# B's diagonals of a Mamba scan: stored value by value into a zeroed DRAM image and loaded back, instead of built by three engines

### What does this kernel compute?

```python
x = x + 0.5 * ffn(layernorm(x), ...)           # mixture of experts, 64 experts, top 3
x = x + mamba(layernorm(x), ...)
x = x + 0.5 * ffn(layernorm(x), ...)

def mamba(x, W_in, conv_w, conv_b, W_x, W_dt, b_dt, A_log, D, W_out):   # x: 16 x 256 x 128
    raw, gate = split(x @ W_in)                # 256 channels each
    h = silu(conv1d(raw, conv_w) + conv_b)     # causal, 4 taps
    ts, Bmat, C = split(h @ W_x, [64, 80])     # 64, 16 and 16 columns
    dt = softplus(ts @ W_dt + b_dt)
    dA = exp(dt[..., None] * -exp(A_log))      # 16 states per channel
    dBu = dt[..., None] * Bmat[:, :, None, :] * h[..., None]
    state[t] = dA[t] * state[t-1] + dBu[t]     # the scan
    y = (sum over states of state * C + h * D) * silu(gate)
    return y @ W_out
```

### What was edited?

From chunk 1 on no engine builds diagonals. A DRAM image of 128 x 4096 values is set to zero once, at the end of the first expert layer. For each chunk eight transfers write B's values, one value of 4 bytes at a time, onto the diagonal places of the image; the places are the same for all chunks, so the zeros between them stay. One transfer then loads the 2 MB image into `dB`. Chunk 0 is built as before. The transposes of B and the copies to `BT` go away for the other chunks. The load is issued on SyncE's queue behind the load of C and ahead of the dt rows; the store is issued behind C's store and ahead of dt's.

```diff
+        b_dram = nc.dram_tensor("b_dram", [P * 4096 + 64], FP).ap()
+        b_rows = b_dram[0:P * 4096].rearrange("(p x) -> p x", x=4096)
+        b_diagonal = [b_dram[64 * 4096 * b:64 * 4096 * b + 64 * 4097].rearrange("(s x) -> s x", x=4097)[:, 0:4096]
+                      .rearrange("s (k n t) -> k n s t", k=4, n=NS)[:, :, :, 0] for b in range(2)]
...
+            if f == 0:
+                e.dma_start(b_rows.rearrange("p (r c) -> p r c", c=128),
+                            zeros[:, :].unsqueeze(1).broadcast_to([P, 32, 128])).then_inc(M("b_zeroed"), 16)
             e.wait_ge(*S.at("y_psum", PAIRS))
...
+            def store_diagonals(f):
+                wait(e, "b_zeroed", 16)
+                wait(e, "b_loaded", 16 * (f - 1))
+                for bb in range(2):
+                    for k in range(4):
+                        e.dma_start(b_diagonal[bb][k], bc[0:NS, :].rearrange("n (k b s) -> n b k s", k=4, b=2)[:, bb, k],
+                                    allow_slow_non_contiguous=True).then_inc(M("b_stored"), 16)
+
+            def load_diagonals(b):
+                wait(e, "b_stored", 16 * 8 * b)
+                wait(e, "dbu", STEPS * (b - 1))
+                e.dma_start(dB[b % 2].rearrange("p k n s -> p (k n s)"), b_rows)\
+                    .then_inc(M("b_loaded"), 16)
...
                     if b > 0:
+                        load_diagonals(b)
                         load_rows(b, 0)
...
+                    if f > 0:
+                        store_diagonals(f)
                     for h in range(C2):
                         wait(e, "dt", 2 * f + h + 1)
                         e.dma_start(dt_dram[f, h], DT[:, h, :]).then_inc(M(f"dt_stored{h}"), 16)
...
                 if n == 0:
-                    wait(e, "diag", 2 * q + 2)
-                    wait(e, "diag_pool", q + 2)
-                    wait(e, "diag_act", q)
+                    wait(e, "diag", 2)
+                    wait(e, "diag_pool", 2)
+                    wait(e, "b_loaded", 16 * q)
                     wait(e, "dtuT", 2 * q + 2)
...
-                wait(e, "bt_psum", b)
+                wait(e, "bt_psum", min(1, b))
                 wait(e, "c_stored", 32 * b)
+                wait(e, "b_stored", 16 * 8 * (b - 1))
...
-                    if n in (0, 1, 7, 10) and back:
-                        n0 = 4 * (0, 1, 7, 10).index(n)
-                        diagonal(b, n0, n0 + 4)
...
-                    if n - (3 if q == 0 else 0) in (0, 1) and back:
-                        diagonal(b, n - (3 if q == 0 else 0))
```

More of the change, by code:

```diff
@@ L877, in b_transposes @@
                 wait(e, "bc", b + 1)
[L878 to L881, removed]
                 for k in range(4):
@@ L933, in skip @@
                 if h == 0:
-                    wait(e, "BT", min(NQ, q + 2))
-                    if q >= 1:
-                        wait(e, "diag", 2 * min(NQ, q + 2))
+                    wait(e, "BT", 1)
                     wait(e, "y", 2 * q - 1)
@@ L1005, in mamba_tensor @@
             dt_proj(1, 1)
-            b_transposes(1)
             dbu(0)
@@ L1060, in mamba_tensor @@
                             dt_proj(f, 0)
[L1061 to L1065, removed]
+                    if n == 13 and run:
+                        sum_states(q, 1, 0, 1)
                     if n == 14 and front:
@@ L1136, in bt_copy @@
                 wait(e, "bt_psum", b + 1)
-                wait(e, "diag", 2 * b)
-                wait(e, "diag_pool", b and b + 1)
-                wait(e, "diag_act", b - 1)
                 nc.scalar.activation(BT[:, :, :], ps[:, 4, 0:4 * NS].rearrange("p (k n) -> p k n", k=4), ACT.Copy)\
@@ L1151, in x_copy @@
                     .then_inc(M("x"), 1)
[L1153 to L1159, removed]
             def decays(st):
@@ L1204, in mamba_scalar @@
             softplus_rest(1, 1)
-            bt_copy(1)
             decays(2)
@@ L1240, in mamba_scalar @@
                         softplus_rest(f, 0)
-                    if n == 13 and front:
-                        bt_copy(f)
                     if n == 14 and front:
@@ L1265, in diagonal @@
             def diagonal(b, k):
-                wait(e, "bt_psum", b + 1)
                 wait(e, "BT", b + 1)
-                column = BT[:, k, :] if b < 2 else ps[:, 4, NS * k:NS * k + NS]
-                wait(e, "dbu", STEPS * (b - 1))
+                column = BT[:, k, :]
                 nc.vector.tensor_tensor(dB[b % 2][:, k], fold64[:, :].unsqueeze(1).broadcast_to([P, NS, 64]),
@@ L1407, in mamba_pool @@
                         dtu(q + 1, n)
[L1408 to L1412, removed]
+                    if n == 9 and q == -1:
+                        e.wait_ge(*F[0].at("sum", 8))
+                        diagonal(0, 3)
+                        diagonal(0, 2)
                     if 0 <= STEPS * q + n < STEPS * NQ - 1:
```

### What did one profiled run look like?

One profiled execution on the slowest core, in us unless ns is written; L12 is line 12 of the kernel. 1 busy time (PEld: TensorE's weight loads), 2 busy tenths in 40 slices (PEclk: granted clock), 3 DMA queues, 4 the chain that ended last, 5 costly groups with the idle time before them and its releaser, 6 DMA issues.

```text
span 785.4 us, 27833 instructions
## 1 busy us (share of the span) xinstructions
PE 661.6 (84%) x11802; PEld 394.6 (50%) x11802; DVE 591.7 (75%) x1006; ACT 446.5 (57%) x927; POOL 477.3 (61%) x308
## 2 busy tenths in 40 slices
PE   6538999999977989899999989898987169999857
PEld 2524655566654545454544545454546045555547
DVE  7993444443699999999999999999999944435425
ACT  2401554452789889889897989877614004444420
POOL 3004665540148998989899998999950035555520
PEclk8858999999999899999999999999998579999979
DMA  8997999727283250525225250522019978997438
GB/s 272 399 332 216 342 324 303 230 84 275 93 207 81 59 137 21 134 45 137 58 72 123 58 136 13 132 57 58 4 30 393 357 208 311 315 327 248 152 129 315
DMA packets 87061, 141.07 MB, mean 180 GB/s; under 512 B 9443, under 2 KB 34669, under 8 KB 85664
## 3 DMA queue, kind: packets, MB, share of 16 engines
q1 hardware_dynamic: 82528, 126.99, 52.6%
q0 software_dynamic: 4416, 12.39, 4.3%
HBM read 112.02 MB, written 27.57 MB: 178 GB/s over the span
## 4 chain that ended last, share of the span: by engine, by line
PE 58%; DVE 21%; ACT 6%; issue 5%; DMA 4%; another core or an unknown queue 3%; SPq 1%; POOL 0%; DVEq 0%; ACTq 0%; POOLq 0%
PE ps L925 13%; DVE BIG L1303 9%; PE ps L574 7%; PE ps L547 7%; PE ps L949 5%; PE ps L557 4%; PE ps L601 3%; DMA BIG<-y_dram 2%; PE ps L869 2%; PE ps L971 2%; PE ps L894 2%; PE ps L942 2%; ACT BIG L1173 2%; PE ps L537 2%
## 5 line engine op out<-in xcount | busy, mean ns | idle before, releaser
L1385 POOL TENSOR_TENSOR BIG<-BIG,R 128x1024 f32<-128x1024 f32 x127 | 299.7, 2388 | 26.1 <-DVE BIG L1303 25.9
L1303 DVE TENSOR_TENSOR_SCAN BIG<-BIG,ps 128x1024 f32<-128x1024 f32 x128 | 285.7, 2271 | 5.9 <-PE ps L925 4.8
L925 PE MATMUL ps<-BIG,stack 64*32 64x128 f32 x8192 | 151.7, 277 | 30.7 <-DVE BIG L1303 26.8
L925 PEld LDWEIGHTS ps<-BIG,stack 64*32 64x32 f32 x8192 | 116.1, 107 | 109.2 <-DVE BIG L1303 76.7
L771 POOL DMA_INDIRECT R<-xn_dram,tok_idx x64 | 65.1, 1018 | 90.7 <-DVE row_idx L704 70.9
L782 POOL DMA_INDIRECT y_dram<-BIG,row_idx x64 | 64.6, 1010 | 80.6 <-DVE BIG L728 34.9
L1173 ACT ACTIVATE BIG<-R,An 128x510 f32<-128x510 f32 x128 | 84.3, 710 | 5.9 <-DVE BIG L1303 5.8
L1173 ACT ACTIVATE BIG<-BIG,An 128x510 f32<-128x510 f32 x128 | 83.8, 709 | 0.2
L728 DVE COPY BIG<-ps 128x128 f32<-128x128 f32 x64 | 18.4, 288 | 86.1 <-remote 53.0
L413 ACT ACTIVATE BIG<-ps 128x128 f32<-128x128 f32 x64 | 16.9, 265 | 112.0 <-PE ps L537 75.1
L419 ACT ACTIVATE BIG<-BIG 128x512 f32<-128x512 f32 x64 | 40.2, 628 | 70.8 <-DVE BIG L720 62.0
(11 more groups left out here) (185 smaller groups left out, 957.2 us busy)
## 6 DMA issues: line engine op xcount, KB each, us to landing
BIG<-in_L_ffn_w SPq DMA_DIRECT2D x120, 512.0 KB
y_dram<-zeros SPq DMA_DIRECT2D x6, 2048.0 KB
BIG<-y_dram SPq DMA_DIRECT2D x18, 512.0 KB, 8.9
BIG<-dt_dram SPq DMA_DIRECT2D x32, 256.0 KB, 4.8
R<-c_dram SPq DMA_DIRECT2D x32, 256.0 KB, 4.6
R<-dt_dram SPq DMA_DIRECT2D x32, 256.0 KB, 4.8
xn_dram<-R POOLq DMA_DIRECT2D x2, 2048.0 KB, 11.0
dt_dram<-state_more SPq DMA_DIRECT2D x16, 256.0 KB, 2.1
```

Source lines behind the costliest of these rows:

```text
L925: last = nc.tensor.matmul(ps[CW * slot:CW * slot + CW, 2 * (st % 2) + b, :] .rearrange("p (g k s) -> p k g s", g=2, k=4)[:, k], dT[q % 2][ ...
L1303: nc.vector.tensor_tensor_scan(state[st % 3], dA[:, st % 6].rearrange("p b g t -> p (b g t)"), ps[:, u:u + 2, :].rearrange("p b n -> p (b ...
L1385: nc.gpsimd.tensor_tensor(prod[st % RP], state[st % 3].rearrange("p (b g t) -> p b g t", b=2, g=2), Cf[q % 2][:, 2 * gp:2 * gp + 2].rearra ...
```

### How long did it take before?

| | |
|---|---|
| measured time | 772.18 us (770.76 to 776.74, 3 runs) |
| span of the profiled execution | 785.4 us |
| VectorE, TensorE, GpSimd, ScalarE busy over the span | 75%, 84%, 61%, 57% |
| 386 to 429 us (within the scan stage): VectorE busy | 42.23 of 43 us |
| the same stretch: TensorE, GpSimd, ScalarE busy | 39.36, 40.08, 38.70 us |
| the same stretch: mean busy share of the 16 DMA engines | 0.37, 90 GB/s |
| VectorE's scan, all 128 of them | 285.7 us busy, 5.9 us of waits before them |

### What was expected?

The prediction took VectorE to bound the scan stage: 16.8 us of diagonals removed, cut to 13 us of gain by TensorE's waits, with the added DMA traffic just fitting. It forecast 760 us, range 753 to 820.

### Did it help?

Change in run time: +3.9%.

| | before | after |
|---|---|---|
| measured time | 771.47 us (769.01 to 776.74, 4 runs) | 803.49 us (798.69 to 806.67, 4 runs) |
| ratio | | 1.0387, 95% interval 1.0348 to 1.0426 |
| from the first scan's start to the last one's | 348.4 us | 373.6 us |
| VectorE busy within the scan stage | 341.09 of 350.40 us | 326.98 of 375.90 us |
| DMA bytes, packets | 141.07 MB, 87061 | 158.08 MB, 150421 |

A forecast was written before the change was run, and what follows sets the result against it.

The forecast's parts named there:

- VectorE bounds the scan stage, and two diagonals of 1.20 us go from seven chunks: Scan stage: VectorE sets the time of each 44.8 us chunk; dropping two diagonals in seven chunks frees 16.8 us.
- TensorE, busy 39.4 of 43 us, stays just under the new period, and 13 us are gained: Scan stage: TensorE fits the new chunk period of 42.4 us but may give some waits back, leaving 13 us of gain.
- The store takes 15 to 31 us, at 30 to 60 ns for each 4-byte packet: Added store of 8192 values per chunk: 512 packets for each of 16 DMA engines, 15 to 31 us, likeliest 20.
- The load takes 6 us: Added load of 2.1 MB per chunk: some 6 us at about 350 GB/s.
- The DMA engines have just room: 42 us of 42.4: Per chunk: store, load and 16 us of earlier transfers sum to 42 us, just fitting 42.4 if little is idle.
- the 405 us forecast as the limit: SyncE's queue: the store begins near 360 us, later loads must follow before about 405 us, leaving about 28 us for it.
- the way to the slower side that the prediction named: Store in each chunk: 4-byte writes of 80 ns or more make it 41 us; slower by over 1% had chance 0.38.
- seven chunks of 63 us: Scan stage at 80 ns a write: DMA engines need about 63 us a chunk, so the kernel ends near 890 us.
- those of 53 us: Scan stage at 60 ns a write: the prediction put the kernel's end at about 810 us.

### Why was the prediction wrong?

The prediction was 760 us, 12 us faster. Measured were 803.49 us, 32 us slower (ratio 1.0387, 1.0348 to 1.0426).

**The main cause of the outcome** is the added DMA traffic, above all the 2 MB load per chunk at the place where it was put, right among other loads. While the 16 DMA engines are full, TensorE's instructions come late: it stands still in the middle of a step, its clock drops to half behind a long stop, and the scan waits for dBu. With only loads of 512 bytes per partition and the stores made once, the kernel took 775.71 us; with the full loads put back it took 799.14 us, with the stores put back instead 788.82 us, with both 803.49 us. Between 245 and 560 us, in the scan stage, TensorE's stops "for issue" ahead of the dBu products went from 1.7 to 19.6 us. Where the 2 MB went is of no matter: copied from DRAM to DRAM, with the stores made once, they gave 798.80 us. That what comes late is the instructions is shown by the traces. With the full loads and the stores made once, a step of 64 products without a wait in it broke off after 28. For the 8 us from 380 us no instruction packet moved, where there is one every 5 us otherwise; the next one ended at 389.4 us, and TensorE went on at 390.81 us. And the stops have a fixed place: all 58 stops of TensorE's products for issue of 1 us or more, in seven kernels with the change or a part of it, begin a whole number of 256 recorded instructions behind each other. That is the block which one instruction packet brings: TensorE ran 254 recorded instructions in the mean from one packet to the next in the kernel before, and 255 in the kernel after. The kernel before has no such stop. Their sum goes roughly with the time: 3.8 us of them at 775.71 us, 12.4 at 788.82, 13.6 at 790.57 (the load moved, see below), and 19.4 to 23.1 in the kernels of 796.26 to 803.49 us. The Trainium skill, "Runtime: NRT & Kernel Launch", section "Instruction fetch mechanics", says that a sequencer refills its instructions in blocks of 16 KiB over a DMA queue of its own. The trace agrees, with 17 packets for 0.28 MB on queue q8. The page calls the cost of such a refill "mostly hidden"; here the traces differ, with the 3.35 us stop, and the measurement decides.

Point by point:

- *VectorE bounds the scan stage, and two diagonals of 1.20 us go from seven chunks.* Right in what was removed: VectorE was busy 326.98 us in the stage instead of 341.09, 14 us less where 16.8 were counted.
- *TensorE, busy 39.4 of 43 us, stays just under the new period, and 13 us are gained.* This step failed on its own. With the diagonals off the engines and nearly none of the new transfers, the stage shrank by 3 us and the time was 775.71 us beside 774.09 us (ratio 0.9989 to 1.0054). A mean of 39.4 of 43 says nothing of where in a chunk TensorE's work falls. With TensorE busy 317 of 348 us, VectorE stood waiting in 17.7 us of 315 instead of 7.5, 9.6 of it for TensorE. Late instructions are at most a part of this: TensorE's stops for issue on the dBu products came to 7.9 us instead of 1.7. How the missing gain divides between TensorE's own work and late instructions stays open beyond that.
- *The store takes 15 to 31 us, at 30 to 60 ns for each 4-byte packet.* The term was far too large. In 364 to 366 us, 2398 packets took 52.8% of 16 engines, which is 7 ns each. SyncE needs 9.17 us to issue the eight transfers, and with the engines half idle in that stretch, it is the issuing that sets the store's length.
- *The load takes 6 us.* This was too short: it landed a median 12.5 us after its issue, with other loads ahead of it and behind it, and 8.3 us when it was moved away from them.
- *The DMA engines have just room: 42 us of 42.4.* They had more room, 56% busy over a chunk of 50 us, which is 28 us. The load of the diagonals was issued at 371.71 us and landed about 384 us, well ahead of the 405 us forecast as the limit. So the sum on the queue was no danger, and the way to the slower side that the prediction named, too long a store, wasn't the one that came. Its figures don't follow from its own terms either: 45 us from 360 to 405 us, less 6 for the load and 16 for the transfers of before, would leave 23 us for the store and not 28, and seven chunks of 63 us in place of 44.8 end near 900 us and not 890, those of 53 us near 830 and not 810.
- *The step that failed and decided the outcome.* The prediction asked of the transfers only whether they end in time. It gave no price to what full DMA engines do to the other engines, and that price was 23 to 28 us: 799.14 us with the loads, 803.49 with loads and stores, beside 775.71 with nearly none of either. The prediction knew a stretch of the kernel before with the engines 90.4% busy, 404 to 407.2 us. There the full stretches are short: the share was 1.04 in 368 to 373 us, but 0.15 in the 5 us ahead of it and 0.06 in the 3 us behind it, and TensorE came through without a stop for issue of 1 us. The change made one of about 18 us (0.97 and 0.94 busy in 366 to 386 us).
- *The clock* was left out of the sum. After TensorE had stood for 2.3 us it was granted at 0.50, that is 1.2 GHz, and it averaged 0.66 in 376 to 386 us; over the stage it was 0.95 instead of 0.99. In the kernel with the stores made once, the groups behind the stop of 3.35 us took 1.93 and 2.08 us instead of 1.07 and 1.13. The Trainium skill, "TensorE: Matmul & The Clock Gate", section on the HAM clock gate, gives 1.2 GHz as the idle level and 2.4 GHz as the busy one; this trace agrees with both, with shares of 0.50 and 1.00 of full speed.

The order of the transfers matters as well: with the 2 MB load moved some 15 us later, into a stretch where the DMA engines were otherwise little used, the whole change took 790.57 us (ratio 1.0191, 1.0121 to 1.0262). Beside the 788.82 us with the stores and nearly no load, the load costs 1.8 us there, where it cost 14.7 at its first place. The change is still slower than before, and with the stores and the load nearly gone it was no faster either (775.71 us), so a better order alone is not likely to make it pay.

### What carries over to other kernels?

DMA bandwidth that lies idle is not free where an engine runs through thousands of small instructions: TensorE takes its instructions over the same DMA engines, and a long full stretch starves it. Here full stretches of some 5 us did no such harm, one of 18 us did. Look in the trace for idle time with the releaser "issue" inside a group that has no wait, and see whether such stops lie a fixed number of instructions apart. Keep bulk transfers short and away from other transfers; the same 2 MB cost 14.7 us in a crowd and 1.8 us alone. Before moving work off the busiest engine, first run the kernel with that work simply left out; here this would have shown that 15 us less on VectorE shorten the stage by 3 us and the measured time by nothing.

### What did the hardware show that was not expected?

- A 4-byte packet from SBUF to DRAM took about 7 ns of a DMA engine, where issuing is what paces the store (1.15 us for each transfer of 1024 values). The DMA view of the kernel after, 364 to 366 us:

```profile
DMA packets 2398, 0.01 MB, mean 5 GB/s; under 512 B 2398, under 2 KB 2398, under 8 KB 2398
...
q1 hardware_dynamic: 2398, 0.01, 52.8%
```

- The loss from a 2 MB transfer was the same for rows of 16 KB and of 2 KB (799.14 and 796.26 us), and for SBUF and DRAM as its target (799.14 and 798.80 us). All three with the stores made once.
- The costs don't add up: 23.4 us for the loads alone and 13.1 us for the stores alone, but 27.8 us for both (all against the 775.71 us with nearly none of either).
- TensorE's instructions come late although the memory has bandwidth left: it stood 4.5 us up to 429.37 us, in the kernel with loads of 512 bytes per partition, while the full DMA engines moved 221 GB/s.
